# Full-row low passes for an expert tile's gate and up, in gate-then-up order

**Profiler page.** One profiled execution on the slowest core, in us unless ns is written; L12 is line 12 of the kernel. 1 busy time (PEld: TensorE's weight loads), 2 busy tenths in 40 slices (PEclk: granted clock), 3 DMA queues, 4 the chain that ended last, 5 costly groups with the idle time before them and its releaser, 6 DMA issues. The chain is left out here.

```text
span 572.9 us, 12621 instructions; the slowest of 8 cores (568.9 to 574.0 us)
## 1 busy us (share of the span) xinstructions
PE 508.2 (89%) x4437; PEld 362.2 (63%) x4437; DVE 492.0 (86%) x1249; ACT 358.6 (63%) x909; POOL 314.9 (55%) x348
## 2 busy tenths in 40 slices
PE   1967587799899999999999999999999998999985
PEld 1945354755668566866667666856686666665654
DVE  3779989779799999999999999989999999977553
ACT  2157387458664975777585966587558758655421
POOL 8557355413863585538734874376634655483422
PEclk9959669869999999999999999999999999999989
DMA  8645020000001200030002100120000000000100
GB/s 233 228 137 132 11 86 0 23 1 2 2 1 36 93 1 2 6 122 2 2 1 69 60 1 2 43 87 1 2 25 20 3 2 21 23 3 0 37 8 24
DMA packets 9734, 22.20 MB, mean 39 GB/s; under 512 B 1382, under 2 KB 4582, under 8 KB 9672
## 3 DMA queue, kind: packets, MB, share of 16 engines
q1 hardware_dynamic: 9672, 21.41, 12.4%
HBM read 16.59 MB, written 2.41 MB: 33 GB/s over the span
## 5 line engine op out<-in xcount | busy, mean ns | idle before, releaser
L572 POOL TENSOR_TENSOR resth_lo<-fh,resth_hi 128x8 f16<-128x8 f32 x96 | 29.4, 307 | 118.1 <-ACT fh_hi L771 118.0
L574 POOL TENSOR_TENSOR fh_lo<-fh,fh_hi 128x384 f16<-128x384 f32 x96 | 89.0, 927 | 0.0
L1010 DVE SCALAR_TENSOR_TENSOR conv<-xpad,cols,conv 128x392 f32<-128x392 f32 x96 | 84.7, 884 | 2.3
L763 ACT ACTIVATE ft<-gate 128x392 f32<-128x392 f32 x96 | 47.3, 493 | 54.8 <-PE gate L1544 53.1
L1562 PE MATMUL down<-down_hi,fh_hi 128*128 128x192 f16 x288 | 71.6, 248 | 10.2 <-DVE acc L1237 9.5
L1214 DVE SCALAR_TENSOR_TENSOR ft<-ft,gate 128x392 f32<-128x392 f32 x96 | 53.5, 557 | 24.0 <-ACT ft L763 23.6
L1564 PE MATMUL down<-down_hi,fh_lo 128*128 128x192 f16 x288 | 71.1, 247 | 0.0
L1563 PE MATMUL down<-down_lo,fh_hi 128*128 128x192 f16 x288 | 71.1, 247 | 0.0
L1223 DVE TENSOR_TENSOR fh<-ft,up 128x392 f32<-128x392 f32 x96 | 52.6, 548 | 0.5
L1320 PE MATMUL mix<-tok_hi,pat_hi 128*98 128x192 f16 x192 | 37.9, 261 | 14.6 <-ACT pat_hi L600 11.9
L771 ACT ACTIVATE fh_hi<-fh 128x384 f16<-128x384 f32 x96 | 49.4, 515 | 0.0
(11 more groups left out here) (298 smaller groups left out, 1785.3 us busy)
## 6 DMA issues: line engine op xcount, KB each, us to landing
patches<-in_patches SPq DMA_DIRECT2D x16, 588.0 KB, 6.4
out<-acc SPq DMA_DIRECT2D x8, 288.0 KB, 2.2
ft<-in_experts_gate SPq DMA_DIRECT2D x2, 384.0 KB, 3.6
fh<-in_experts_up SPq DMA_DIRECT2D x2, 384.0 KB, 3.7
acc<-h SPq DMA_DIRECT2D x8, 73.5 KB
conv<-in_tok_w SPq DMA_DIRECT2D x1, 576.0 KB, 3.8
y<-in_out_weights SPq DMA_DIRECT2D x1, 576.0 KB, 13.1
zb<-in_w SPq DMA_DIRECT2D x1, 547.0 KB, 10.1
```

The costliest lines, as they stand in the source:

```text
L574: gp.tensor_tensor(fh_lo[:, e % 2, k, :], fh[:, (t - 1) % 2, 0:MAIN], fh_hi[:, e % 2, k, :], ALU.subtract).then_inc(flo_ready.sem, 1)
L763: A(ft[:, t % 2, :], gate_ps[t % 2][:, 0:T], ACT.Tanh, scale=0.5).then_inc(ft_ready.sem, 1)
L1010: ins = V.scalar_tensor_tensor(out, xpad[:, k, :, tap:tap + TOKENS], col["conv_w"][:, TAPS * k + tap:TAPS * k + tap + 1], out, ALU.mult, A ...
```

**Timings so far.**

| | before |
|---|---|
| time, median of 3 (range) | 575.24 us (574.97 to 576.43) |
| the profiled execution: time, span of the page's core | 575.95 us, 572.9 us |
| spans of the 8 cores | 568.9 to 574.0 us |
| TensorE busy | 508.2 us (89%), 4437 matmuls |
| TensorE weight loads busy | 362.2 us (63%) |
| VectorE busy | 492.0 us (86%) |
| ScalarE busy | 358.6 us (63%) |
| GpSimd busy | 314.9 us (55%) |
| granted clock, mean of each core | 0.945 to 0.954 |

**Task.**

```python
h = patches(x) @ W.T + b + pos                    # 196 tokens of 192 an image
h = h + mamba_block(layernorm(h))                 # state-space block with a gate
n = layernorm(h)                                  # the input of the experts
def expert(n, gw, uw, dw):                        # 192 -> 384 -> 192
    return (silu(n @ gw) * (n @ uw)) @ dw
# one shared expert, and 3 routed ones weighted by a sigmoid top-2 router
h = h + expert(n, *shared) + sum(combine[e] * expert(n, *routed[e]) for e in range(3))
```

**Patch.** The low pass of gate takes all 128 rows: `wgub_lo` whole against a new buffer `fb_gate`, whose partitions 0 to 63 hold the high part and whose others are zero. The low pass of up takes `wgub_lo` whole against `fb_up`, whose partitions 0 to 63 are now zero. The zeros are written once, by GpSimd, ahead of the first group. ScalarE writes `fb_gate` once a group, one more copy in step t2b. The five passes of gate now come first, then the five of up.

```diff
-CONSTS = 22
+CONSTS = 24
...
-        fb_up = sb("fb_up", [128, T], F16)
+        fb_gate, fb_up = sb("fb_gate", [128, T], F16), sb("fb_up", [128, T], F16)
...
-            for upper_rows in (w1b_lo[KB:128, :], rb_lo[KB:128, :], bs[STATE:128, :], cs[STATE:128, :]):
+            for upper_rows in (w1b_lo[KB:128, :], rb_lo[KB:128, :], bs[STATE:128, :], cs[STATE:128, :], fb_gate[KB:128, :]):
                 gp.memset(upper_rows, 0.0).then_inc(s_const, 1)
+            gp.memset(fb_up[0:KB, :], 0.0).then_inc(s_const, 1)
...
                 A(fb_up[KB:128, :], mix("t2b", g)[0:KB, 0:T], ACT.Copy)
+                A(fb_gate[0:KB, :], mix("t2b", g)[0:KB, 0:T], ACT.Copy)
                 A(restb_hl[0:KB, rest_of(g)], mix("t2b", g)[0:KB, MAIN:T], ACT.Copy)
                 hi_a(g, "t2b", fb_hl[0:KB, :], hi2_ready)
...
-                for w in range(2):
+                for w, (hi_rows, full_sem) in enumerate(((fb_gate, gate_full.sem), (fb_up, up_full.sem))):
                     M(out[w], gua_hi[w][:, cols], fa_hi[:, :], start=True, stop=False, skip_group_check=True)
                     M(out[w], gua_lo[w][:, cols], fa_hi[:, :], start=False, stop=False, skip_group_check=True)
                     M(out[w], gua_hi[w][:, cols], fa_lo[:, :], start=False, stop=False, skip_group_check=True)
                     M(out[w], gub_hi[w][:, cols], fb_hl[:, :], start=False, stop=False, skip_group_check=True)
-
-                M(out[0], gub_lo[0:KB, cols], fb_hl[0:KB, :], start=False, stop=True, skip_group_check=True).then_inc(gate_full.sem, 1)
-                M(out[1], gub_lo[KB:128, cols], fb_up[KB:128, :], start=False, stop=True, skip_group_check=True).then_inc(up_full.sem, 1)
+                    M(out[w], gub_lo[:, cols], hi_rows[:, :], start=False, stop=True, skip_group_check=True).then_inc(full_sem, 1)
```

**After the run.** The edit saved 0.56% of the run time.

| | before | after |
|---|---|---|
| time, median (range) | 575.29 us (574.84 to 576.43) | 572.5 us (570.3 to 573.39) |
| ratio after / before, 95% interval | | 0.9944 [0.9924, 0.9963] |
| the profiled execution: time, mean span of its 8 cores | 575.95, 571.8 us | 570.3, 567.4 us |
| TensorE / its weight loads, busy (the page's core, here and below) | 508.2 / 362.2 us | 502.8 / 376.0 us |
| VectorE / ScalarE / GpSimd, busy | 492.0 / 358.6 / 314.9 us | 487.8 / 358.8 / 314.6 us |

By its ratio the change makes the kernel 3.2 us faster. In a later series the same kernel gave 0.9965 [0.9947, 0.9984], 2.0 us; the two intervals overlap, so about 2 to 3.2 us is what is known of its size.

A forecast was written before the change was run, and what follows sets the result against it. TensorE and VectorE were both taken as nearly full in the steady stretch, with VectorE's fixed-order inputs mattering too. Sum: 575.2 - 1 (tile) - 4 (earlier gate) + 1.5 (copy) = 571.7 us, range 567.5 to 575.3.

The forecast's parts named there:

- The early gate: Expert tiles: gate's bank full 0.76 us earlier, shorter tanh waits; gains 1.5 us steady, 2.5 last groups, 4 us together.
- TensorE's shorter tile: TensorE's ten passes per expert tile: 1.69 us becomes 1.67, 2 us over 96 tiles, counted as 1 us.
- The new copy: ScalarE, once a group before the copy VectorE awaits: 0.488 us each, 3.9 us in eight, 1.5 us let through.
- The way to the other side: Copy delays every group by its full 3.9 us, earlier gate returns only 2: about 577 us; slower had chance 0.10.

The follow-up runs named there:

- the early gate alone: The kernel before with its two 64-row low passes moved between gate's four passes and up's four, no copy added: 570.52 us, ratio 0.9918.

**Why the prediction held, and where its terms missed.**

The main cause of the measured gain is that gate's bank is full earlier in each expert tile, 0.77 us after the change, so that ScalarE's tanh and VectorE's product with it can start earlier. With the pair of 64-row low passes moved ahead of up's four other passes, and no other change, the kernel took 570.5 us against 574.8, a ratio of 0.9918 [0.9897, 0.9938]. With the change's 128-row passes and copies but both low passes at the tile's end, so that gate was full only 0.10 us earlier, it took 574.9 us, a ratio of 0.9998 [0.9984, 1.0012]. The change beside it, which differs in the order of the passes alone, took 573.5 us, a ratio of 0.9965; in the first series it had given 0.9944.

- **The total.** 571.7 us was forecast, 3.5 us under the time before. The ratio gives 3.2 us, the median 572.5 us. The direction held and so did the size, the latter in part by luck: in the second series the same kernel gained 2.0 us, and all three terms were mis-sized, with errors that partly cancel.
- **The early gate, forecast at 4 us.** It was argued from the pass order that gate would be full 0.76 us earlier, and from VectorE's waits for ScalarE's tanh what that is worth. The trace shows 0.77 us, and the waits for the tanh between 200 and 470 us fell from 4.7 to 2.7 us as a mean of eight cores, so the mechanism was right. (Up's bank, forecast to be full as before, is full 0.06 us later.) The order alone is worth 4.7 us in the kernel before, but in the change, where the tile is shorter already, only 1.9 us. The forecast put 1.5 us of the 4 in the steady groups and 2.5 us in the last ones, by where the waits were long. The traces do not bear that out. From the first tile's tanh of group 1 to that of group 6, mean of eight cores in one profiled execution each, the early gate alone took 296.6 us against 298.8, 2.2 us less; from there to the end it took 85.5 against 87.3, 1.8 us less. After 500 us the waits for the tanh fell from 13.2 to 8.6 us in the change's trace, but those for TensorE's down products rose from 6.5 to 10.2: at the end a wait was mostly exchanged for the next one.
- **TensorE's shorter tile, forecast at 0.02 us a tile and 1 us in all.** The size of a tile was right: 1.695 us before and 1.677 after, as the mean of one core's steady tiles (most go from 1.69 to 1.66, but a tile in front of the 98-row scan products takes 1.75, where it was 1.69). What it is worth depends on the rest. With both low passes last and the new copy made in one group only, the kernel gained 2.8 us, of which gate's 0.10 us may have a part. With the early gate it gained nothing more: 0.9923 [0.9898, 0.9947] with 128-row passes and a single copy, 0.9918 with the 64-row pair, whose tile takes 0.047 us more, 4.5 us over 96 tiles. So the forecast's 4 and 1 us do not add as it added them: with 128-row passes, the early gate and a single copy the two together gave 4.4 us. That they do not add is shown; which wait they share was not traced to one.
- **The new copy, forecast at 1.5 us of its 3.9.** This term was too small by 0.9 us, and here the reasoning missed as well. With the copy made in the first group only, the kernel was 2.4 us faster than the change beside it, so seven copies cost 2.4 us. With all eight copies, but each behind the copy that VectorE waits for, the ratio was 0.9898 [0.9877, 0.9919] against the change's 0.9944 and 0.9965: 2.6 to 3.9 us faster, though not timed side by side. The forecast let part of the cost go by ScalarE's spare time (ScalarE is 63% busy), and named the delay to VectorE only as the way to a slower kernel. The delay is what the copy cost: VectorE stood 4.1 us in 8 waits ahead of its first instruction on the copied rows, where it had stood 0.8 us in 2. With the copy made in the first group only, that wait was 1.2 us as a mean of eight cores, against 4.1 with all eight copies: 2.9 us for seven copies, beside the 2.4 us of time. The price of a copy was set too high, on the other hand: its record lasts 0.49 us, but it put the next copy off by only 0.38 us, 3.1 us in eight groups. Next to none of that was hidden, as in the kernel before VectorE reached this point only 0.06 to 0.35 us after the copy into `fb_hl` had ended in six groups, and 0.4 us ahead of its end in the first and the last.
- **The way to the other side, about 577 us.** It needed the copy's full 3.9 us and an early gate worth only 2 us; with the 1 us of the shorter tile its own terms give 575.2 - 1 - 2 + 3.9 = 576.1 us. An early gate worth 1.9 us in the change is what was measured. But the shorter tile gave more than 1 us beside it, 4.4 us for the two together, and the copies cost 2.4 and not 3.9.

The Trainium skill, Perfetto Trace Analysis, section Per-instruction lifecycle, under Tensor Engine Instruction, says that ScalarE and VectorE work through their queues strictly in order. The trace agrees: `fb_hl`, for which VectorE waited, was copied at 475.25, behind `fb_gate` at 474.80. So a copy put ahead of another that waits for the same bank delays it, however idle the engine is on average, here by 0.38 us.

**What to carry to other kernels.**

Where two engines are both nearly full and a result passes through a third, look at when the first half of a double result is complete before looking at the cost of the passes: moving the last passes of the pair ahead of up's other four, with a tile 0.03 us longer, was worth more than the whole change. Put an added copy behind the one that another engine waits for; an engine's average load did not tell what it costs here, the wait at that step did. Gains that are each real alone (4.7 and 2.8 us here, 4.4 us together) need not add, so the parts of a combined change should be timed apart.

**What the runs showed of the hardware.**

- Two 64-row passes on different halves of the rows start together (306.88 and 306.88 in the trace before, 441.08 and 441.08 with the early gate alone), but start 0.26 us after the 128-row pass ahead of them, and the next pass 0.27 us after them, where 128-row passes follow each other at 0.165 us. The pair takes 0.53 us of TensorE's time from the pass before it to the pass after, and with two 128-row passes in the pair's place the same distance is 3 x 0.165, 0.50 us: running side by side saves nothing there. The Trainium skill, TensorEngine Tiling (Array Packing), section Tiling Modes, states that a change of tiling mode, not of tile alone, drains TensorE. The trace agrees as far as it shows a pause of about 0.1 us on either side of the pair.
- A similar step of 0.09 us appears when a unit with a 98-row, 64-column operand (`wgt`, `xdt`) follows a 128-row pass: the tile ahead of it takes 1.75 us instead of 1.66. In the kernel before, where the 64-row pair stood last, the same tile took 1.69 us and no step was seen. Some tiles ahead of a projection take 1.75 us as well, for a reason that was not looked for. In the mean the steady tiles of one core gained 0.018 us, where most of them gained 0.035.
- A ScalarE copy of 64x392 recorded at 0.49 us delayed what stands behind it by less: with one more of them the copy into `fb_hl` ended 1.435 us after the first copy's start where it had been 1.052, 0.38 us later, in each of the 8 groups of core 0.
